# Expert names loaded eight a step, first weights beside attention, a batch placed in one unit, two matmuls in bf16

**Trace summary.** One profiled execution on the slowest core, in us unless ns is written; L12 is line 12 of the kernel. 1 busy time (PEld: TensorE's weight loads), 2 busy tenths in 40 slices (PEclk: granted clock), 3 DMA queues, 4 the chain that ended last, 5 costly groups with the idle time before them and its releaser, 6 DMA issues. The chain is left out here.

```text
span 1382.6 us, 31476 instructions
## 1 busy us (share of the span) xinstructions
PE 1062.8 (77%) x11008; PEld 607.9 (44%) x11008; DVE 841.4 (61%) x2623; ACT 700.2 (51%) x1486; POOL 664.9 (48%) x735
## 2 busy tenths in 40 slices
PE   6619999999999999999987697787777777767100
PEld 3304334444444444444432475565555555555100
DVE  1759888875777758778731252555665665656333
ACT  4620767654556545556464356666555555555100
POOL 5000122210256545556455577714746747575775
PEclk9965899997899979999977669899788788898555
DMA  3681143320234313342221667777667666676321
GB/s 125 225 269 43 53 158 122 120 96 10 102 130 150 119 34 124 127 144 106 96 104 36 171 172 228 256 236 246 213 218 238 196 215 215 218 227 206 109 59 54
DMA packets 152821, 206.26 MB, mean 149 GB/s; under 512 B 44790, under 2 KB 76252, under 8 KB 152668
## 3 DMA queue, kind: packets, MB, share of 16 engines
q1 hardware_dynamic: 134876, 166.50, 36.9%
q0 software_dynamic: 17792, 37.78, 9.1%
HBM read 89.64 MB, written 114.30 MB: 148 GB/s over the span
## 5 line engine op out<-in xcount | busy, mean ns | idle before, releaser
L1174 DVE TENSOR_REDUCE top<-ps_top 128x1 f32<-128x512 f32 (+1 forms) x512 | 307.5, 649 | 96.2 <-PE ps_top L1299 51.2
L1121 ACT ACTIVATE prob<-ps_s 128x512 f32<-128x512 f32 (+1 forms) x512 | 265.4, 575 | 158.2 <-PE ps_s L1316 102.2
L1651 POOL DMA_INDIRECT rows<-expert_out,idx x256 | 268.4, 1049 | 135.1 <-issue 75.8
L1773 DVE TENSOR_SCALAR late<-w_all 128x192 f32 x1008 | 197.6, 266 | 178.9 <-issue 142.6
L555 POOL DMA_INDIRECT expert_in<-x_ring,idx x256 | 254.0, 992 | 83.3 <-issue 68.8
L1299 PE MATMUL ps_top<-k,q 56*128 56x512 bf16 (+3 forms) x768 | 233.4, 356 | 29.5 <-DVE causal L1260 28.1
L1316 PE MATMUL ps_s<-q,k 56*128 56x512 bf16 (+3 forms) x768 | 207.9, 346 | 6.7 <-ACT prob L1121 2.9
L1942 PE MATMUL bank<-late 128*64 128x64 f32 x2304 | 115.9, 253 | 98.0 <-DVE late L1773 93.9
L1079 POOL TENSOR_SCALAR_AFFINE_SELECT prob<-prob 128x512 f32<-128x512 f32 x128 | 81.9, 648 | 216.1 <-ACT prob L1121 127.5
L1332 PE MATMUL ps_o<-prob,v_now 128*32 128x512 f32 (+3 forms) x1536 | 177.6, 537 | 3.4 <-ACT prob L1121 1.8
L1942 PEld LDWEIGHTS bank<-late 128*64 128x64 f32 x2304 | 95.2, 160 | 128.8 <-issue 116.9
(11 more groups left out here) (214 smaller groups left out, 1379.3 us busy)
## 6 DMA issues: line engine op xcount, KB each, us to landing
expert_in<-zeros SPq DMA_DIRECT2D x16, 2304.0 KB, 10.5
xg<-expert_in SPq DMA_DIRECT2D x144, 256.0 KB
expert_out<-y SPq DMA_DIRECT2D x144, 256.0 KB
q<-q_split SPq DMA_DIRECT2D x32, 224.0 KB
k<-k_split SPq DMA_DIRECT2D x32, 224.0 KB
expert_in<-x_ring,idx POOLq DMA_INDIRECT x256, 2.3
rows<-expert_out,idx POOLq DMA_INDIRECT x256
q_split<-part SPq DMA_DIRECT2D x8, 384.0 KB, 2.6
```

Of the source, the lines that this page charges most:

```text
L1121: act.activation(prob[:, slot + heads[0], 0:n], bank[:, 0:n], ACT.Exp).then_inc(prob_ready, 1)
L1174: nc.vector.reduce_max(top[:, heads[0], cols[0]:cols[0] + 1], scored, AX.X).then_inc(top_taken, 1)
L1651: pool.indirect_dma_start(rows[t % 3][:, k, :], None, m.ys[t // KT], bass.IndirectOffsetOnAxis(ap=m.idx[:, t, k:k + 1], axis=0)).then_inc( ...
L1773: done = nc.vector.tensor_scalar(w_st[n % WST][:, q, :], of[:, bass.ds(e, 1), :].rearrange("p o w -> p (o w)"), 1.0, None, ALU.mult)
```

**Timings so far.**

| | before |
|---|---|
| median of 2 runs | 1390.12 us |
| profiled execution, its own time | 1384.3 us |
| profiled execution, span of the trace | 1382.6 us |
| busy: TensorE, VectorE, ScalarE, GpSimd | 77%, 61%, 51%, 48% |
| mean granted TensorE clock | 0.842 of full speed |

**Reference program.**

```python
k, q = _layernorm(k, kln_g, kln_b) * scale, _layernorm(q, qln_g, qln_b) * scale
att = softmax(where(causal, -inf, q @ k.T))
x = _layernorm(x + (att @ v) @ Wo.T + bo)

logits = x @ router_w.T + expert_bias
probs = sigmoid(logits)
top_w, top_idx = top_k(probs, 8)
top_w = 2.5 * top_w / (sum(top_w) + 1e-9)
routed = sum over the 8 of top_w[e] * (silu(x @ w_gate[e].T) @ w_down[e].T)
shared = silu(x @ w_gate_shared.T) @ w_down_shared.T
out = _layernorm(x + routed + shared)
```

**Change tried.** Five edits. (1) The registers with the experts' names: VectorE loads eight adjoining ones before every step, where it loaded four times seven before every fourth; ScalarE loads one before every step, where it loaded four before every fourth. (2) The weight buffers are kept beside attention, and the first four loads are issued in units 0 and 1 of the last batch. (3) Both chunks of a batch are ranked, packed, sorted and numbered in unit 2; the scatters start later and have more places. (4) The bias matmul and the base matmul, float32 with one row, take bf16 parts: one matmul with 96 rows (three parts on rows 0, 32 and 64), and two matmuls with one row. (5) For that, VectorE makes the parts of the bias ahead of its first work in attention, and two more copies for each batch.

```diff
 # finish, ScalarE
-    if i % NAMED == 0:
-        act.reg_load(experts_of, te_row[b].rearrange("o (n q) -> o n q", q=PAGES)[:, i:i + NAMED, PAGES - 1])
+    act.reg_load(expert_of, te_row[b][0:1, PAGES * i + DVE_PAGES:PAGES * (i + 1)])
 # finish, VectorE (NAMED = 4, PAGES = 8, DVE_PAGES = 7)
-    experts_of = [dve.alloc_register(f"expert{n}_{q}") for n in range(NAMED) for q in range(DVE_PAGES)]
+    experts_of = [dve.alloc_register(f"expert{q}") for q in range(PAGES)]
-    if i % NAMED == 0:
-        dve.reg_load(experts_of, te_row[b].rearrange("o (n q) -> o n q", q=PAGES)[:, i:i + NAMED, 0:DVE_PAGES])
+    dve.reg_load(experts_of, te_row[b][0:1, PAGES * i:PAGES * (i + 1)])
 # attend, SyncE, last batch
     if not last:
         loads.start(sp, b + 1, g)
+    elif g < GROUPS - 1:
+        for n in range(weights.BUFS)[2 * g:2 * g + 2]:
+            weights.load(sp, n)
 # finish, SyncE
-    for n in range(WN):
-        load_w(n)
+    for n in range(weights.BUFS, weights.BUFS + 2):
+        weights.load(sp, n)
     for c in C:
         route.store_x1(sp, c)
-    for n in range(WN, W_LOADS):
-        load_w(n)
+    for n in range(weights.BUFS + 2, W_LOADS):
+        weights.load(sp, n)
 # attend, where in a unit the placing stands
-    K_RANK, K_PACK, K_SORT, K_ROWS = {2: (9, 12), 3: (3, 6)}, {2: (14, 18), 3: (8, 12)}, {2: (16, 20), 3: (10, 14)}, {2: 22, 3: 16}
-    K_SCATTER = (0, 1, 4, 12, 13, 16, 17, 24, 26, 27, 29, 30, 32, 33, 35, 36)
+    K_RANK = {8: (0, 0), 10: (0, 1), 17: (1, 0), 19: (1, 1)}
+    K_PACK, K_SORT = {12: (0, 0), 14: (0, 1), 21: (1, 0), 24: (1, 1)}, {13: (0, 0), 15: (0, 1), 22: (1, 0), 25: (1, 1)}
+    K_ROWS = {16: 0, 27: 1}
+    K_SCATTER = (0, 1, 4, 5, 12, 13, 16, 17, *range(24, 38))
 # Route.score
-    self.nc.tensor.matmul(to, self.cst[0:1, C_ONE:C_ONE + P], self.eb_row[0:1, :], start=True, stop=False)
+    self.nc.tensor.matmul(to, m.plain[0:96, :], m.bias[:, :], start=True, stop=False)
 # Route.rank
-    done = self.nc.tensor.matmul(to, self.cst[0:1, C_ONE:C_ONE + P], m.base[0:1, :], start=False, stop=True)
+    for n in range(2):
+        done = self.nc.tensor.matmul(to, m.plain[0:1, :], m.base_parts[n][0:1, :], start=False, stop=n == 1)
 # Route.place_experts, VectorE, once a batch
+    self.nc.vector.tensor_copy(m.base_parts[0][:, :], m.base[:, :]).then_inc(m.base_ready, 1)
+    ...
 # attend, VectorE, ahead of the first block's maxima
+    nc.vector.tensor_copy(m_.plain[:, :], cst[:, C_ONE:C_ONE + P]).then_inc(m_.moe_consts, 1)
+    nc.vector.memset(m_.bias[:, :], 0.0).then_inc(bias_made, 1)
+    for n in range(3):
+        whole = route.eb_row[:, :] if n == 0 else rest[n - 1]
+        dve.wait_ge(bias_made, 3 * n + 1)
+        nc.vector.tensor_copy(part, whole).then_inc(bias_made, 1)
+        ...
```

More of the change, by code:

```diff
@@ L109, in build @@
         o_ring = sb("o_ring", [P, 2, KT, P])
-        moe = Moe(sem, sb, dram)
+        moe = Moe(sem, sb, dram, cst)
+        weights = Weights(sem, sb, wg, wd)
         attn = ExitStack()
@@ L123, in build @@
             route = Route(nc, passed, moe, cst, wT, rwT, bo_row, eb_row, o_ring, x)
-            attend(nc, sem, passed, loads, qk_stored, cst, v_all, q6, k6, o_ring, route)
-        finish(nc, sem, passed, cst, sgT, sdT, o_ring, moe, route, wg, wd, out)
+            attend(nc, sem, passed, loads, qk_stored, cst, v_all, q6, k6, o_ring, route, weights)
+        finish(nc, sem, passed, cst, sgT, sdT, o_ring, moe, route, weights, out)
 def project(nc, asb, sem, loads, x, weights, bo, gains, rw, eb, wgs, wds, consts,
@@ L407, with __init__ @@
 class Moe:
-    def __init__(self, sem, sb, dram):
+    def __init__(self, sem, sb, dram, cst):
         self.xs = [dram(f"expert_in{b}", [FIRST + ROWS_B, EMB]) for b in range(BATCH)]
@@ L422, in __init__ @@
         self.chosen = sb("chosen", [P, P], BF16)
+        self.plain = cst[:, C_AVG:C_AVG + P // 2].bitcast(BF16)
+        self.bias = cst[0:96, C_CENTER:C_CENTER + EXPERTS // 2].bitcast(BF16)
         self.minus = sb("minus", [P, 1])
@@ L447, in __init__ @@
         self.e = arena.take(CT * EXPERTS)
+        self.base_parts = [self.e[:, n * EXPERTS // 2:(n + 1) * EXPERTS // 2].bitcast(BF16) for n in range(2)]
         self.key = [arena.take(CT * EXPERTS) for _ in range(2)]
@@ L479, in __init__, with load, wait @@
         self.moe_consts = sem("moe_consts")
+class Weights:
+    TURNED = 4
+    STEPS = EXPERTS // TURNED
+    LOADED = 2 * TURNED
+    LOADS = EXPERTS // LOADED
+    BUFS = 4
+    def __init__(self, sem, sb, wg, wd):
+        self.wg, self.wd = wg, wd
+        self.xg, self.y, self.rows = sb("xg", [P, 4 * CH]), sb("y", [P, 3 * CH]), sb("rows", [P, 3 * TOPK * P])
+        size = CT * P + (self.LOADED + 1) * INTER
+        parts = [self.rows[:, 0:size], self.rows[:, size:2 * size], self.xg[:, 0:size], self.y[:, 0:size]]
+        self.g_nat = [one[:, 0:CT * P].rearrange("p (n h) -> p n h", h=P) for one in parts]
+        self.d_nat = [one[:, CT * P:] for one in parts]
+        self.loaded = [sem(f"wn_loaded{n}") for n in range(self.BUFS)]
+        self.turned = sem("weights_turned")
+    def load(self, sp, n):
+        k, first = n % self.BUFS, max(n * self.LOADED - 1, 0)
+        if n >= self.BUFS:
+            sp.wait_ge(self.turned, 2 * (n - self.BUFS) + 2)
+        sp.dma_start(self.g_nat[k], self.wg.rearrange("e i h -> (e i) h")[n * self.LOADED * INTER:(n + 1) * self.LOADED * INTER, :]
+                     .rearrange("(n p) h -> p n h", p=P)).then_inc(self.loaded[k], 16)
+        if n == 0:
+            sp.dma_start(self.d_nat[0][:, 0:INTER], self.wd[0]).then_inc(self.loaded[0], 16)
+        sp.dma_start(self.d_nat[k].rearrange("p (e i) -> p e i", i=INTER)[:, first - n * self.LOADED + 1:, :],
+                     self.wd[first:(n + 1) * self.LOADED, :, :].rearrange("e h i -> h e i")).then_inc(self.loaded[k], 16)
+    def wait(self, pe, n):
+        k = n // 2 % self.BUFS
+        pe.wait_ge(self.loaded[k], 32 * (n // 2 // self.BUFS + 1) + (16 if k == 0 else 0))
 class Ring:
@@ L607, in rank @@
         s, m = self.s, self.m
-        pe.wait_ge(m.base_ready, 3 * (c // CPB) + 3)
+        pe.wait_ge(m.base_ready, 5 * (c // CPB) + 5)
         s.wait_free(pe, ("k", c, h))
@@ L731, in plan @@
         if b:
-            dve.wait_ge(m.base_ready, 3 * b)
+            dve.wait_ge(m.base_ready, 5 * b)
         self.nc.vector.tensor_scalar(m.need, t.bank(("n", b))[:, 0:EXPERTS], 1.0 / (PAGE << UPPER), (PAGE - 1) / 2 / PAGE, ALU.mult, ALU.add
@@ L745, in place_experts @@
         m = self.m
-        dve.wait_ge(m.base_ready, 3 * b + 1)
+        dve.wait_ge(m.base_ready, 5 * b + 1)
         if ("k", CPB * b - 1, 1) in self.s.at:
@@ L749, in place_experts @@
         self.nc.vector.tensor_tensor(m.base[:, :], m.upto, m.need, ALU.subtract).then_inc(m.base_ready, 1)
-        dve.wait_ge(m.base_ready, 3 * b + 2)
+        dve.wait_ge(m.base_ready, 5 * b + 2)
         self.nc.vector.tensor_scalar(m.base[:, :], m.base[:, :], float(PAGE << UPPER), float(FIRST << UPPER), ALU.mult, ALU.add
                                      ).then_inc(m.base_ready, 1)
+        dve.wait_ge(m.base_ready, 5 * b + 3)
+        self.nc.vector.tensor_copy(m.base_parts[0][:, :], m.base[:, :]).then_inc(m.base_ready, 1)
+        dve.wait_ge(m.base_ready, 5 * b + 4)
+        self.nc.vector.tensor_tensor(m.base_parts[1][:, :], m.base[:, :], m.base_parts[0][:, :], ALU.subtract).then_inc(m.base_ready, 1)
     def name_pages(self, dve, b):
@@ L756, in name_pages @@
         dve.wait_ge(m.mask_ready, CPB * (b + 1))
-        dve.wait_ge(m.slots_sorted, 4 * b + (1 if b < BATCH - 1 else 3))
+        dve.wait_ge(m.slots_sorted, 4 * b + 3)
         for a in range(4):
@@ L774, in pack @@
             dve.wait_ge(m.mask_ready, CPB * (c // CPB + 1))
-            if c % CPB and c < CHUNKS - CPB:
-                dve.wait_ge(m.te_ready, 3 * (c // CPB) + 2)
         key, to = m.key[c % 2].bitcast(U32), m.packed[n].bitcast(U32)
@@ L840, in weigh, with attend @@
         dve.wait_ge(m.weights_worked, 5)
-def attend(nc, sem, passed, loads, qk_stored, cst, v_all, q6, k6, o_ring, route):
+def attend(nc, sem, passed, loads, qk_stored, cst, v_all, q6, k6, o_ring, route, weights):
     ctx = ExitStack()
@@ L887, in attend @@
         masked = sem("masked")
+        bias_made = sem("bias_made")
         prob_used = sem("prob_used")
@@ L944, in attend @@
         K_ROOT = 12
-        K_COUNT, K_PLACE, K_NAME = 2, 5, 25
-        K_RANK, K_PACK, K_SORT, K_ROWS = {2: (9, 12), 3: (3, 6)}, {2: (14, 18), 3: (8, 12)}, {2: (16, 20), 3: (10, 14)}, {2: 22, 3: 16}
-        K_SCATTER = (0, 1, 4, 12, 13, 16, 17, 24, 26, 27, 29, 30, 32, 33, 35, 36)
+        K_COUNT, K_PLACE, K_NAME = 2, 5, 30
+        K_RANK = {8: (0, 0), 10: (0, 1), 17: (1, 0), 19: (1, 1)}
+        K_PACK, K_SORT = {12: (0, 0), 14: (0, 1), 21: (1, 0), 24: (1, 1)}, {13: (0, 0), 15: (0, 1), 22: (1, 0), 25: (1, 1)}
+        K_ROWS = {16: 0, 27: 1}
+        K_SCATTER = (0, 1, 4, 5, 12, 13, 16, 17, *range(24, 38))
```

(68 more changed lines are left out.)

**Predicted.** The prediction took VectorE with its register loads to bound the 152 expert steps, and TensorE, 96% busy, to count in attention. Its sum was 1390 - 44 - 9 - 5 + 3, about 1335 us, range 1275 to 1440.

**Outcome.** Faster: a run takes 8.5% less time than it did.

The kernel after takes 1271.34 us (median of 2 runs, 1269.34 to 1273.35) against 1390.12 us: a ratio of 0.915, 95% interval 0.904 to 0.926. Where runs of one kernel lie further apart, the fastest of them are compared with the fastest.

The account below looks back on a forecast made before the run.

Parts of the forecast that it names:

- VectorE and its register loads bound the steps: 152 expert steps: VectorE's 1.80 us work plus 1.28 us loads, 3.08 us a step, leave no slack; ScalarE and TensorE wait.
- One load of eight adjoining names a step costs up to 0.99 us, 44 us gained: Expert steps: load bounded by ScalarE's four scattered registers, 0.99 us; VectorE needs 2.79 us a step, 0.29 less, 44 us gained.
- A load costs its time, spread over the steps that it serves: Expert steps: VectorE's 5.12 us load of 28 registers before every fourth step was counted as 1.28 us a step.
- If a load costs by the register, eight cost 1.68 us and the kernel 1440 us: Expert steps, rival: 0.30 us plus 0.17 a register; VectorE needs 0.4 us more a step; chance of over 2% slower 0.26.
- The float32 matmuls with one row cost 0.1 us each too much, 9 us: Attention, TensorE 96% busy: 96 one-row float32 matmuls, 0.40 us each, become 0.1 us cheaper each in bf16; 9 us gained.
- Early weights save the first wait, 5 us, and nothing later: Start of weight turning: the first matmul's wait, 762.7 to 767.7, goes, 5 us; later loads and last routing limit as before.
- The scatters stay hidden: Attention: scatters cost nothing, since GpSimd has time beside attention and the first gathers wait for stored rows.
- The parts of the bias cost 3 us at the start: Ahead of VectorE's first work in attention: making the bias parts costs an estimated 3 us.

**Why the prediction was right in its side and too small in its size.**

It foresaw 55 us less, and 119 us less were measured. The main cause is the one it named: the register loads with the experts' numbers ("names"), VectorE's above all. With the old loads alone put back into the kernel after, it takes 1337.03 us, 66 of the 119 us that the change gained, and the 152 steps go from 374 to 432 us.

- *VectorE and its register loads bound the steps.* Right for the kernel before: in the 434 us of the steps, VectorE's engine or its sequencer was at work for 417. But its busy time (266 us) and its loads (188 us) add up to more than the stage, because 37 us of the loads lay beside work; the prediction added the two, 3.08 us a step where a step took 2.86, as if nothing overlapped. After the change the two cover 313 of 374 us, and VectorE waits 26.6 us in the steps for TensorE to free a staging buffer: it no longer fills them.
- *One load of eight adjoining names a step costs up to 0.99 us, 44 us gained.* The mechanism was right, and two terms of the sum were off in opposite ways. The load takes 0.62 us in the median, not 0.99. And the prediction counted the whole difference between the old and the new load, 1.28 less 0.99 us a step, as time gained; counted so, 0.62 us would have given 0.66 us a step, 100 us. The stage gained 60 us, and the kernel with the old loads lost 66. That 44 us came this near is in part luck.
- *A load costs its time, spread over the steps that it serves.* The sum rested on this, and it seems not to hold. Loads of seven names before every step add up to 181 us, and the old loads, 28 names before every fourth step, put back, to 188 us; yet the steps took 411 and 432 us. That the long load costs more than its time was read from these two runs and not tested alone.
- *If a load costs by the register, eight cost 1.68 us and the kernel 1440 us.* The rival was drawn through two forms, 28 names at 5.12 us and four scattered ones at 0.99 us. It did not hold: seven adjoining names take 1.15 us and eight 0.62. The Trainium skill, "Runtime: NRT & Kernel Launch", section "Instruction fetch mechanics", puts a register load at about 200 ns a register even in bulk, which it tells of the loads that the runtime puts in; the loads here are a kernel's own, from SBUF. The loads of 28 (183 ns each) and of seven (164 ns each) come near that; eight adjoining ones, at 77 ns each, do not, and the measurement decides.
- *The float32 matmuls with one row cost 0.1 us each too much, 9 us.* This is the step that failed worst. Put back alone, they cost 46 us (the two fastest of four runs took 1318 and 1319 us, the profiled run after 1273), 42 of them in attention and 10 in the turning of the weights, while the steps came out 7 us shorter. Their own time is about 2 us in a unit of attention with router scores, 12 us in the six such units, which is already more than the whole term. The rest in these units, 28 us, is TensorE's clock: in the middle of the router scores with the float32 bias matmul of one row it fell from 2.4 to 1.2 GHz in two of the six units before and in four of six with the matmuls put back, and such a unit then takes 47 to 49 us instead of 40.5. Float32 with 128 rows (1273.75 us) and bf16 with one row left these units at 39 to 41 us. In the six profiles without a float32 bias of one row, all 36 such units stand at 0.96 to 1.00. So in these units the clock fell below 0.96 only where the bias was both float32 and a single row. The prediction read the clock's share of 0.85 between 300 and 400 us and did not ask what it was.
- *Early weights save the first wait, 5 us, and nothing later.* Half right. Loading them late again costs 12 us. In the profile the boundary between attention and the last stage is 6.0 us longer and the turning of the weights 10 us, while two other stages were 6.5 us shorter. In the turning, TensorE runs dry for 4.4 us because the next loads stand behind the stores of the tokens in the queue; the rest of the 10 us goes with a clock of 0.83 in place of 0.96, whose reason is open.
- *The scatters stay hidden.* Missed in one place. GpSimd, which scatters the tokens, now ends 6.2 us after TensorE's last unit, where it ended 1.2 us after, and the boundary stays at 14.7 us (13.8 before): what the early weights spare there is given back. Six profiles show that GpSimd's end sets the start of the last stage: the first turn comes 8.5 us after it, and 10.6 to 16.1 us after TensorE's end. That the placing of a batch in one unit makes GpSimd end later was not run alone.
- *The parts of the bias cost 3 us at the start.* Right: from VectorE's first instruction of attention to the first score it takes 5.6 us, 2.8 before.

The single runs do not add up exactly: 63, 46 and 9 us by the profiled executions are 118 us, and the profiled executions differ by 111. The set-up (+1.6 us) and the placing, which was not run alone, lie in that difference, and so does the clock, which did not fall in the same units in each run: with the matmuls put back it fell in four units, in the kernel before in two.

**What to carry to other kernels.**

Where an engine's work and its register loads together fill the step, the form of the load is worth a run: here it paid to fetch names as whole groups of eight adjoining words before every step, even if one of them is not needed. Do not price such a load by its whole time before looking how much of it lies beside the engine's work. Where the granted clock dips though TensorE has no gap, look at which matmuls run there; a bias added by a float32 matmul with a single row cost several times its own duration here, and all rows or bf16 avoided it. A transfer issued ahead can help twice if something later in the same queue waits for a computation.

**What the runs showed of the hardware.**

- A register load from SBUF took, by its form (medians): one name 0.27 to 0.37 us, four scattered ones 0.99, six adjoining 0.82, seven adjoining 1.15, eight adjoining 0.62, sixteen adjoining 1.47 (least 1.09), four times seven 5.12. One reading fits them all: a fetch of about 0.3 us for every four adjoining names and one for each name left over (1, 4, 3, 4, 2, 4 and 16 fetches). It is a fit, not a test, and the long runs all began at a multiple of eight words of the table, so what another start would cost is open. The Trainium skill, "DMA: Bandwidth & Descriptors", section "Latency and other measured facts", gives about 600 ns as the least that a tensor_load takes; a single name took 0.27 to 0.37 us here.
- A register load ran in part beside its engine's own work: in the steps of the kernel after, 77 of 111 us of VectorE's loads, in those of the kernel before 37 of 188 us.
- TensorE's granted clock fell to half while its records left no gap, 5.00 of 5.00 us in the stretch of the fall and 4.93 in the one before. The Trainium skill, "TensorE: Matmul & The Clock Gate", Part 1, tells of a gate that lowers the clock to 1.2 GHz when the engine has been idle; the two levels agree with the rows (0.50 and 1.00), and the idleness does not show here. What was running were router scores with float32 bias matmuls of one row; why these and not the other two forms is open.
- Whether the clock falls there is not fixed by the program: two of six units before, four of six with the matmuls put back, the same instructions in each.
- These matmuls are not all that it falls behind: with the old register loads put back, without a float32 matmul of one row, it was 0.50 from 498.2 to 511.7 us, near the start of a unit without router scores, with TensorE busy for 13.50 of the 13.50 us.
